# Graph layer with routed experts: second expert weight streamed per slot, neighbour sums kept by relation

## What was changed

In the graph layers the ring of sums is laid out as relation by node instead of node by relation, so the one-hot columns are ordered by relation, VectorE adds 8 runs of 16 columns per half, and TensorE reads the ring itself as its stationary operand. The staging copies on ScalarE go; the clearing of the ring part waits for the node's product instead of the copy. The small root operand has two buffers, and the last node of a layer has a PSUM bank of its own. In the expert stage W2 is no longer kept in SBUF: each slot loads both weights (1,024 KB each) in two buffers, SyncE issues the loads of slot s+2 around the store of slot s-1, and TensorE's loop has eight slots to a turn instead of two and loads no expert number.

```diff
-RC = RING * REL
+RN = RING + WN
-READY, ZERO = 8, 14
+READY, ZERO = 8, 17
-STAGE, POST, TURN, BACK = READY, 19, 23, 26
-PIECES = {12: (0,), 13: (1,), 14: (2,), 15: (3,), 16: (4,), 17: (5,)}
-LAST_PIECES = {10: (0,), 11: (1, 2), 12: (3, 4), 13: (5,)}
+STAGE, LAST_STAGE, POST, TURN, BACK = 4, 11, 19, 23, 26
+PIECES = {9: (0,), 10: (1,), 11: (2,), 12: (3,), 13: (4,), 14: (5,)}
+LAST_PIECES = {9: (0, 1), 10: (2,), 11: (3,), 12: (4,), 13: (5,)}
...
-        agg_w = carve(KD * (RC + WC))
-        agg = agg_w.rearrange("p (k n) -> p k n", k=KD)
-        aggst_w = carve(KD * REL * P)
-        aggst = aggst_w.rearrange("p (k r n) -> p k r n", k=KD, r=REL)
+        agg_w = carve(KD * REL * RN)
+        agg = agg_w.rearrange("p (k r n) -> p k r n", k=KD, r=REL)
...
+        w2s_w = [carve(HC * D) for _ in range(2)]
+        w2s = [w.rearrange("p (q n) -> p q n", q=HC) for w in w2s_w]
...
 # SyncE
-            for q in [*range(W2_LOW, HC), *range(W2_LOW)]:
-                if q == 0:
-                    sp.wait_ge(S["layer_done"], LAYERS)
-                sp.dma_start(w2q[q].rearrange("p (e n) -> p e n", e=EXP), W2.rearrange("e (q p) n -> q p e n", p=P)[q]).then_inc(s_w2, 16)
...
 # load_weights(s, c), after W1
+                if not (isinstance(s, int) and s < 2):
+                    sp.wait_ge(S["out_mm"], s - 1)
+                sp.dma_start(w2s[c], W2[bass.ds(e, 1), :, :].rearrange("o (q p) n -> p (o q) n", p=P)).then_inc(s_w2[c], 16)
...
-            def feed(i, more):
+            def store_rows(s, c):
+                sp.wait_ge(S["out_back"], s + 1)
+                sp.dma_start(slot_rows(ys_dram[0:SLOTS, :], s), orow[c]).then_inc(s_ys[c], 16)
+
+            def feed(i, c, first, last):
+                s = 2 * i + c
+                if not last:
+                    sp.wait_ge(S["xs_turned"], s + 1)
+                    sp.dma_start(xs[c], slot_rows(xs_dram, s + 2)).then_inc(s_xs[c], 16)
+                    sp.wait_ge(S["hid_mm"], 2 * s + 2)
+                if not first:
+                    store_rows(s - 1, 1 - c)
+                if not last:
+                    load_weights(s + 2, c)
...
 # ScalarE
-                for k in range(KD):
-                    wait(act, "node_ready", NT * l + t + 1)
-                    wait_apart(act, "node_mm", NT * l + t)
-                    nc.scalar.copy(aggst[:, k, :, :], agg[:, k, at:at + TC].rearrange("p (n r) -> p r n", r=REL)).then_inc(S["stage_full"], 1)
...
 # VectorE
-                wait(dve, "stage_full", KD * (NT * l + t + 1))
-                nc.vector.memset(agg[:, :, at:at + TC], 0.0).then_inc(S["agg_zero"], 1)
+                wait(dve, "node_mm", NT * l + t + 1)
+                nc.vector.memset(agg[:, :, :, at:at + P], 0.0).then_inc(S["agg_zero"], 1)
...
-                                acc = agg[:, :, bass.ds(wins[j], WC)]
-                                nc.vector.tensor_tensor(acc, acc, bank[EDGE_BANKS[u % 3]][:, 0:KD * WC].rearrange("p (k n) -> p k n", k=KD),
+                                acc = agg[:, :, :, bass.ds(wins[j], WN)]
+                                nc.vector.tensor_tensor(acc, acc, bank[EDGE_BANKS[u % 3]][:, 0:KD * WC].rearrange("p (k r n) -> p k r n", k=KD, r=REL),
                                                         ALU.add).then_inc(S["tile_add"], 1)
...
 # TensorE
-                    if r == 0:
+                    if r == 0 and general:
                         wait_apart(pe, "stage_full", KD * n + k + 1)
-                    m = nc.tensor.matmul(o, aggst[:, k, r, :], wrel[:, k, r * D:(r + 1) * D], start=False, stop=c == CALLS - 1)
+                    elif c == 0:
+                        wait_apart(pe, "node_ready", n + 1)
+                    m = nc.tensor.matmul(o, agg[:, k, r, at:at + P], wrel[:, k, r * D:(r + 1) * D], start=False, stop=c == CALLS - 1)
...
-            def outer(s, c):
-
-                e = pe.value_load(slot_exp[0:1, bass.ds(s, 1)], min_val=0, max_val=EXP - 1)
+            def outer(s, c, load):
+
                 wait(pe, "out_back", s - 1)
+                pe.wait_ge(s_w2[c], 16 * load)
...
-                    m = nc.tensor.matmul(bank[5 + c][:, 0:D], hTq[c][:, q, :], w2q[q][:, bass.ds(e * D, D)],
-                                         start=q == 0, stop=q == HC - 1)
+                    m = nc.tensor.matmul(bank[5 + c][:, 0:D], hTq[c][:, q, :], w2s[c][:, q, :], start=q == 0, stop=q == HC - 1)
                 m.then_inc(S["out_mm"], 1)
...
-            with pe.Fori(1, SLOT_T // 2 - 1) as i:
-                slot(i, True)
+            with pe.Fori(1, SLOT_T // 8 - 1) as i:
+                slots(i, False)
```

More of the change, by code:

```diff
@@ L74 @@
 SLOT_T = (TOPK * N_NODES + EXP * (P - 1)) // P
-SLOT_T += SLOT_T % 2
+SLOT_T += -SLOT_T % 8
 SLOTS = SLOT_T * P
@@ L81 @@
 FFW = 3 * EXP + 2
-W2_LOW = 5
 IOTA = 512
@@ L144, in gps_layer @@
         xT = carve(D)
-        hT = carve(D)
+        hT = [carve(D) for _ in range(2)]
         bias_row = carve(LAYERS * D)
@@ L157, in gps_layer @@
         e_loc = carve(EC * P).rearrange("p (c n) -> p c n", c=EC)
+        e_off = carve(EC * P).rearrange("p (c n) -> p c n", c=EC)
         e_win = carve(EC)
-        e_win8 = carve(EC)
         e_wini = carve(EC).bitcast(I32)
@@ L182, in gps_layer @@
         used[0] = 0
-        w2q = [carve(EXP * D) for _ in range(W2_LOW)]
         b2_all = carve(EXP * D)
         w1s = [carve(KD * HF).rearrange("p (k n) -> p k n", k=KD) for _ in range(2)]
+        w2s_w = [carve(HC * D) for _ in range(2)]
+        w2s = [w.rearrange("p (q n) -> p q n", q=HC) for w in w2s_w]
+        back_w = [carve(TG * D) for _ in range(4)]
         assert used[0] <= mark
         used[0] = mark
-        w2q += [carve(EXP * D) for _ in range(HC - W2_LOW)]
         gcols = carve(EXP * KD).rearrange("p (e k) -> p e k", e=EXP)
@@ L227, in gps_layer @@
         xsT = [yT[:, i, :, :] for i in range(2)]
-        back = [w2q[q][:, 0:TG * D].rearrange("p (j d) -> p j d", j=TG) for q in range(4)]
+        back = [back_w[q].rearrange("p (j d) -> p j d", j=TG) for q in range(4)]
         ghot = onehot_w[:, 0:TC]
@@ L234, in gps_layer @@
         EDGE_BANKS = (0, 1, 2)
-        NODE_BANK, TURN_BANK, ROUTER_BANK = 3, 4, 5
+        NODE_BANK, LAST_BANK, TURN_BANK, ROUTER_BANK = 3, 6, 4, 5
         PREP_BANKS, CTX_BANK, IOTA_BANK = (5, 6), 3, 7
@@ L255, in gps_layer @@
         s_w1 = [ctx.enter_context(nc.semaphore(f"w1_in{c}")) for c in range(2)]
-        s_w2 = ctx.enter_context(nc.semaphore("w2_in"))
+        s_w2 = [ctx.enter_context(nc.semaphore(f"w2_in{c}")) for c in range(2)]
         s_xs = [ctx.enter_context(nc.semaphore(f"xs_in{c}")) for c in range(2)]
@@ L317, in gathered, with place_of, node_bank @@
             return (fills(slot) * l + turn + 1) * 16
+        def place_of(t, par):
+            return P * (t % 2 if isinstance(t, int) else 1 - par)
+        def node_bank(t):
+            return bank[LAST_BANK if is_int(t, NT - 1) else NODE_BANK]
         def tile_of(a, t):
@@ L381, in _ @@
             sp.dma_start(br_sb[0:1, :], br.rearrange("(o n) -> o n", o=1)).then_inc(S["ffw_in"], 16)
-            for q in [*range(W2_LOW, HC), *range(W2_LOW)]:
-                if q == 0:
-                    sp.wait_ge(S["layer_done"], LAYERS)
-                sp.dma_start(w2q[q].rearrange("p (e n) -> p e n", e=EXP), W2.rearrange("e (q p) n -> q p e n", p=P)[q]).then_inc(s_w2, 16)
+            sp.wait_ge(S["layer_done"], LAYERS)
             sp.dma_start(b2_all, b2.rearrange("(o e) n -> o (e n)", o=1).to_broadcast([P, EXP * D])).then_inc(S["b2_in"], 16)
@@ L403, in _ @@
                 sp.dma_start(xs[c], slot_rows(xs_dram, c)).then_inc(s_xs[c], 16)
-            def feed(i, more):
-                for c in range(2):
[L407 to L419, removed]
+            def store_rows(s, c):
[11 more added lines that the diff above has]
+                    load_weights(s + 2, c)
+            for c in range(2):
+                feed(0, c, c == 0, False)
+            with sp.Fori(1, SLOT_T // 2 - 1) as i:
+                for c in range(2):
+                    feed(i, c, False, False)
+            for c in range(2):
+                feed(SLOT_T // 2 - 1, c, False, True)
+            store_rows(SLOT_T - 1, 1)
             for c in range(2):
@@ L544, in ring, with h_stage @@
                 nc.scalar.copy(idx_ring[:, CH * half:CH * half + n], idx_i[:, bass.ds(CH * q, n)]).then_inc(S["ix_ready"], 1)
-            def h_stage(l, t):
+            def h_stage(l, t, par):
                 if l == 0:
@@ L551, in h_stage @@
                     wait(act, "hT_made", NT * (l - 1) + t + 1)
-                wait_apart(act, "node_mm", NT * l + t)
-                nc.scalar.copy(hT, tile_of(hT_all, t)).then_inc(S["h_staged"], 1)
-            def stage_in(l, t, at):
-                h_stage(l, t)
-                for k in range(KD):
-                    wait(act, "node_ready", NT * l + t + 1)
-                    wait_apart(act, "node_mm", NT * l + t)
```

(81 more changed lines are left out.)

## The computation

```python
agg = segment_sum(x[src], edge_type * N_NODES + dst)          # per relation and node
h   = relu(einsum('rnd,rde->ne', agg, W) + x @ root + bias)   # 3 such layers, the last with sigmoid
x   = x + h + linear_attention(layernorm(x))
# feed-forward part: 8 experts, each token takes its best two
probs = softmax(xt @ Wr + br);  top_p, top_idx = top_k(probs, 2)
xe = xn * ln_g[e] + ln_b[e]
h  = gelu(xe @ W1[e] + b1[e])      # 256 -> 1024
y  = h @ W2[e] + b2[e]             # 1024 -> 256
out = x + sum over the two experts of weight * y
```

## Where the time went without the edit

| | |
|---|---|
| median of three runs | 5046.74 us (5038.14 to 5051.43) |
| the profiled execution | 5046.75 us, span 5045.0 us |
| granted TensorE clock, mean | 0.754 |
| TensorE matmul busy | 3227.4 us (64%) |
| GpSimd busy | 2393.8 us (47%) |
| VectorE busy | 1757.8 us (35%) |
| ScalarE busy | 686.9 us (14%), of it 302.8 us in 150 staging copies |
| indirect row gathers | 2,418, mean 947 ns each on GpSimd |

### Its profile

The page is one execution under the profiler, slowest core; times in us unless marked ns, Lnnn a source line. Parts: engine busy times, 40 slices in busy tenths (PEclk is TensorE's granted clock), DMA queues, the critical chain, the costliest instruction groups (busy, mean ns, idle before and its releaser), DMA issues.

```text
span 5045.0 us, 57998 instructions
## 1 busy us (share of the span) xinstructions
PE 3227.4 (64%) x16126; PEld 2819.5 (56%) x16127; DVE 1757.8 (35%) x3667; ACT 686.9 (14%) x1322; POOL 2393.8 (47%) x2536
## 2 busy tenths in 40 slices
PE   2666666666675666666666656666666666639993
PEld 2555555555564555555565545555555555538883
DVE  4333333333333333333333333434334334411112
ACT  0111111111110101111011011111111111212220
POOL 3554555555544555555555545554555555330003
PEclk8777777777777777777777777776667776769997
DMA  4222222222223222222222242222222222244444
GB/s 131 80 81 76 77 82 82 81 78 82 79 70 101 77 80 82 79 79 78 82 79 79 82 110 75 72 76 70 74 74 73 74 72 72 75 144 156 152 152 130
DMA packets 210905, 447.61 MB, mean 89 GB/s; under 512 B 59599, under 2 KB 115752, under 8 KB 210666
## 3 DMA queue, kind: packets, MB, share of 16 engines
q0 software_dynamic: 120864, 330.20, 22.7%
q1 hardware_dynamic: 86544, 115.01, 6.9%
q10 hardware_dynamic: 3386, 1.24, 0.1%
HBM read 411.22 MB, written 35.05 MB: 88 GB/s over the span
## 4 chain that ended last, share of the span: by engine, by line
PE 48%; another core or an unknown queue 18%; issue 16%; DVE 9%; DVEq 6%; DMA 1%; POOL 1%; SPq 1%; ACT 1%; ACTq 0%; POOLq 0%
PE bank L1261 26%; PE bank L1204 8%; DVE arena L959 5%; DVEq L945 4%; PE bank L1373 4%; PE bank L1362 4%; PE bank L1199 2%; PE bank L1197 1%; POOL arena L508 1%; DVEq L959 1%; PE bank L1141 1%; DVE arena L930 1%; DVEq L266 1%; PE bank L1158 1%
## 5 line engine op out<-in xcount | busy, mean ns | idle before, releaser
L463 POOL DMA_INDIRECT arena<-rows_dram,arena x2418 | 2290.1, 947 | 2065.2 <-ACT arena L544 1291.5
L1261 PE MATMUL bank<-arena 128*128 128x128 f32 x9672 | 1969.5, 364 | 1461.9 <-DVE arena L959 839.5
L1261 PEld LDWEIGHTS bank<-arena 128*128 128x128 f32 x9672 | 1762.5, 264 | 1680.3 <-DVE arena L959 861.8
L959 DVE TENSOR_TENSOR arena<-arena,bank 128x256 f32 x2418 | 1017.9, 421 | 2592.3 <-remote 1213.8
L1204 PE MATMUL bank<-arena 128*128 128x256 f32 x2400 | 626.1, 403 | 1.7 <-issue 1.0
L1204 PEld LDWEIGHTS bank<-arena 128*128 128x128 f32 x2400 | 466.7, 207 | 57.6 <-issue 2.6
L561 ACT COPY arena<-arena 128x1024 f32<-128x1024 f32 x150 | 302.8, 2066 | 912.6 <-DVE zcol L908 454.4
L930 DVE TENSOR_TENSOR arena<-bank,arena 128x1408 f32<-128x1408 f32 x222 | 355.7, 1603 | 39.4 <-DMA arena<-in_L_ffn_br_dram 23.8
L508 POOL DMA_INDIRECT arena<-ys_dram,pos x50 | 48.5, 970 | 498.9 <-DMA ys_dram<-arena 484.0
L1373 PE MATMUL bank<-arena,hT_all 128*128 x896 | 207.6, 385 | 37.1 <-issue 19.0
L544 ACT COPY arena<-arena 128x11 int32 (+1 forms) x222 | 44.3, 201 | 1296.9 <-PE bank L1261 751.3
(11 more groups left out here) (173 smaller groups left out, 872.7 us busy)
## 6 DMA issues: line engine op xcount, KB each, us to landing
arena<-in_L_ffn_W_dram SPq DMA_DIRECT2D x112, 512.0 KB, 4.2
arena<-rows_dram,arena POOLq DMA_INDIRECT x2418
arena<-in_L_ffn_W_dram SPq DMA_DIRECT2D x8, 1024.0 KB
arena<-xs_dram SPq DMA_DIRECT2D x56, 128.0 KB
ys_dram<-arena SPq DMA_DIRECT2D x56, 128.0 KB, 1.7
rows_dram<-arena SPq DMA_DIRECT2D x50, 128.0 KB
xs_dram<-zrow SPq DMA_DIRECT2D x25, 256.0 KB
arena<-in_L_gnn_weights_dram SPq DMA_DIRECT2D x6, 1024.0 KB
```

Of the source, the lines that this page charges most:

```text
L463: nc.gpsimd.indirect_dma_start(out=gath[:, slot, :], out_offset=None, in_=rows_dram[l], in_offset=bass.IndirectOffsetOnAxis(ap=idx_ring[:, ...
L959: nc.vector.tensor_tensor(acc, acc, bank[EDGE_BANKS[u % 3]][:, 0:KD * WC].rearrange("p (k n) -> p k n", k=KD), ALU.add).then_inc(S["tile_a ...
L1261: mm = nc.tensor.matmul(bank[EDGE_BANKS[u % 3]][:, k * WC:(k + 1) * WC], gath[:, slot, k * P:(k + 1) * P], onehot[:, slot, :], start=True, ...
```

## Measured

New time over old: 1.0479, so slower.

The changed kernel took 5286.31 us in the median of 8 runs (5279.50 to 5303.67), the kernel before 5047.29 us (5038.14 to 5052.36). The ratio is 1.0479, with a 95% interval of 1.0465 to 1.0493: slower by 239 us. The profiled execution took 5276.38 us and its span is 5274.5 us, 229.5 us more than before.

The account below looks back on a forecast made before the run. The prediction took a TensorE-ScalarE-GpSimd chain to pace the graph layers and a nearly saturated TensorE the expert stage. It summed 5047 - 230 + 60 = 4877 us, and said 4890 us, range 4750 to 5060.

Parts of the forecast that it names:

- That the row numbers wait for ScalarE's staging copies, and so GpSimd for them: Graph layers: copies hold ScalarE 3.95 us, GpSimd idles 3.62 us; without them 3 us a span, 216 us on 72 spans.
- That the first piece of the product now lies inside the first chunk but leaves the middle one: Graph layers: the chunk gains the node product's first piece, the next, which carried all six, loses it; 3 us a span remain.
- That VectorE's add of 16-column runs lasts as long as before: Graph layers: VectorE's add of 16-column runs was taken to last as long as before, so no cost was counted.
- The expert stage, +60 us forecast: Expert stage: rows behind W2 come about 1.5 us late, 0.4 us saved; net +1.1 us on 56 slots, about +60 us.
- The gap before the output product: Expert stage: 0.68 us gap, part of it loading the expert number; without the number about 0.4 us go.
- That the doubled traffic fits: Expert stage: 2.36 MB a slot instead of 1.31 takes 6.9 us at about 340 GB/s, within a slot of 8.55 us.
- The strongest way to the other side: Copies hide behind VectorE's waits, graph layers gain nothing, slots lose 1.7 us to row loads: 5142 us; slower given 0.15.

## Review

### Why the prediction was wrong

The change made the kernel 4.8% slower (5286 against 5047 us) where 4890 us had been forecast. Three things that came along with the change's ideas cost it, not the ideas themselves: the ring's clearing at tile 17, the node product's pieces moved three tiles forward, and SyncE's order of loads. With all three undone, and direct reading of the ring, the new layout and streamed W2 kept, the kernel took 4838 us, 2.9% less than the kernel before on its chip (4985 us); unaltered it took 5141 us there, 3.2% more. The three are worth 104, 95 and about 102 to 112 us. Set against the 131 us that the staging copies were worth, they give a loss of 170 to 180 us, where 156 us were measured on that chip. The first chip's 239 us are 83 us more than that, and no run explains these.

**That the row numbers wait for ScalarE's staging copies, and so GpSimd for them: right, with the price too high.** With the copies of the kernel before cut to an eighth (seven of eight relations left out of the product), 4987 us became 4856 us. This is 1.8 us a span where the prediction had counted 3 us (216 us in all). That the copies end just before the row numbers in a timeline does not make their whole length the price: the numbers also wait for the chunk's last edge tile. In the timeline that the prediction read, the semaphore updates of the chunk's last three tiles stand at 2018.30 to 2018.42 us and the row numbers at 2018.71, so there the copies held the row numbers back by 0.3 us at most. Nor was that chunk, of 17.08 us, a usual one: first chunks of a span lasted 20.59 us in the mean.

**That the first piece of the product now lies inside the first chunk but leaves the middle one: seen, and wrongly taken as nearly even.** By the diff it is two pieces, at tiles 9 and 10. Putting the pieces back at tiles 12 to 17, with the clearing at tile 27, gained 94.5 us. The first chunk's period fell by 1.01 us, that of the middle one by 0.58 us. So the early places paid nowhere: the first chunk was longer for its two pieces, and the middle one was not the shorter for having fewer. How the middle chunk lost is not shown.

**The clearing was not in the sum at all; this is the step that failed outright.** The diff moves it from tile 14 to tile 17 because it must now wait for the product instead of a copy. Its 1.76 us are the same, but in the changed kernel they come behind VectorE's long stall, when the next chunk's gathers are all issued and GpSimd has nothing to do until this chunk is finished. A chunk is 1.0 us to its first gather, 12.5 us of issues, about 2.5 us to the landing, and then a tail. The clearing in the tail lengthened the chunk by most of its own length, and ahead of a stall it cost next to nothing: with the clearing at tile 27, ahead of the last chunk's stalls, the kernel took 104 us less, the middle chunk went from 21.43 to 19.99 us, and the last one, which now holds the clearing, from 17.75 to 17.64 us. The prediction asked which engines the copies held and did not list again what had still to be done when the last gather lands.

**That VectorE's add of 16-column runs lasts as long as before: right,** 422 against 421 ns.

**The expert stage, +60 us forecast: the mechanism right, the size too small.** The stage lost 108.7 us in the first pair of traces. The gap before the output product went as foreseen, even more of it (0.68 us a slot, 0.4 forecast). But TensorE waited 2.4 to 2.9 us for the rows in most slots, not 1.5. The term that was mis-sized is the time from the end of the output product until the rows are there: the prediction allowed 5.1 us (3.1 for W2, 2 for issue and landing), and in the slot read it was 6.6 us (4800.62 to 4807.26). SyncE asked only 0.8 us into it, and the rows came 5.86 us after they were asked for. In the kernel before such rows were there 2.03 us after SyncE asked (4652.32 to 4654.35 us), so W2 ahead of them cost 3.8 us, and the wait for the output product kept SyncE from asking earlier. The clock had no term at all: the prediction took 1.00 over, but in the changed kernel it fell to 0.50 for 3 to 7 us at a time, 0.96 in the stage's mean, and 13 of the 56 output products took over 4 us instead of 3.7, about 18 us in all. With the rows asked for first a slot fell from 10.16 to 8.41 us in the median, and no output product took over 4 us. The Trainium skill says in DMA: Bandwidth & Descriptors, section Queues, rings and completion order, that on each DMA engine the descriptors of one issuing engine's ring are consumed in their order; the traces agree, with 5.86 us behind W2 and 2.03 us without.

**That the doubled traffic fits: right.** The estimate was about 340 GB/s as the full rate; 291 GB/s at a share of 0.84 went by while TensorE was busy 181 of 200 us.

**The strongest way to the other side had the wrong reason.** It let the copies hide behind VectorE's waits and ended at 5142 us. The copies were not hidden (131 us), and its price for the expert stage, 95 us, was near the 109 us measured; what it lacked is that the graph layers themselves could become slower.

What stays open: why VectorE stalls at all. In the stall it waits for tiles whose matmuls the record shows as long done (below). The runs show where its end falls and what the work behind it costs, not what causes it. Why the first chip loses 83 us more than the other is open too. Nor was it tried apart how much direct reading or the layout changes; on one chip the graph layers end at 4214 us in the kernel before with short copies and at 4200 us in the changed kernel with clearing and pieces put right, so together they cost nothing that these runs show.

### What to carry to other kernels

Find the event that lets the slowest engine start its next round, and write down all that the other engines still have to do when its data lands: work there can cost most of its length (here 1.4 to 1.6 of the clearing's 1.76 us a span), where the same work ahead of a wait cost next to nothing. When a change takes a copy away, look at what the copy allowed to happen early (here a clearing) and price its new place. And where one engine issues all loads in program order, put the small load that is needed first ahead of the large one and ahead of any wait that only the large one needs.

### What the runs showed of the hardware

The record of TensorE and the progress of VectorE part ways by microseconds while gathers are in flight. In the kernel after, twelve matmul records (three edge tiles) begin at 2011.95 and last 1.50 us, yet VectorE, which waits for nothing else, is idle for 8.13 us until 2019.85. The semaphore updates of these three tiles stand in the trace at 2019.72, 2019.78 and 2019.84 us.

```profile
2011.95 1.50 PE L1271 MATMUL bank<-arena 128*128 128x128 f32 x12
...
2020.33 2.07 PE L1271 MATMUL bank<-arena 128*128 128x128 f32 x8 [6.88 <-DVE arena L963]
```

In that timeline the stall ends 3.35 us after the chunk's last gather was issued, in the kernel before at the same place 3.31 us after it (2032.17 to 2035.48). Over the graph layers VectorE is idle for more than 1.8 us before 502 of its adds in the changed kernel and before 483 in the kernel before; 166 of these stalls in each end 15 to 16 us after the first gather of the chunk in flight, which is about when the eleventh has landed. The Trainium skill says in Perfetto Trace Analysis, under Tensor Engine Instruction (MATMUL, LD_WEIGHTS), that a matmul's start is that of its operands' reading and its end an estimate, not an observation; the trace agrees as far as that the end shown can't be what VectorE waited for, and what held the tiles back stays open.

The same kernel differs by chip, and unequally: the kernel before took 5047 us on the first and 4985 to 4987 us on the others, the changed one 5286 and 5141 us, a ratio of 1.048 and 1.032. Of the changed kernel's difference the expert stage holds 10 us and the graph layers 132 us. The number of its stalls that end 15 to 16 us after the first gather differs as well, 166 on the first chip and 128 on the other; that one causes the other is not shown.
